# ScalarE rounds the upper halves of two sets of weight pieces that GpSimd rounded

### What does this kernel compute?

```python
x = x + _L0_cond_ref(...)   # adapter of 64 columns, then a layer norm
x = x + _L1_cond_ref(...)   # gated FFN, one expert per sequence and one shared
#   g = gelu(x @ wi0); l = x @ wi1; (g * l) @ wo, for the expert and for sWi0, sWi1, sWo
#   weights = softmax(relu(gate_in @ g0) @ g1), gate_in from the first token
#   expert_out * w0 + share_out * w1
x = x + _L2_cond_ref(...)   # y = x @ W[subject].T + b
x = x + _L3_cond_ref(...)   # h = gelu(x @ W1 + b1); concat(h @ W2 + b2, h @ We[subject] + be)
```

### Which lines change?

ScalarE's loop of layer 2 gets one more instruction at the end of each step of chunk 1: in steps 0 to 7 it rounds a piece of the fourth layer into `l3h`, in steps 8 to 15 a piece of the second expert into `eh`. GpSimd only subtracts for these pieces, each time after the rounding. The alignment asked for `l3h` and `l3l` goes from 64 to 128 bytes.

```diff
-ROW = 64
+ROW = 128
...
-            def lower_halves(q0, lo, hi):
+            def lower_halves(q0, lo, hi, rounded=None, cols=C1):
                 with pool.Fori(0, NF // SLOTS) as t:
                     for u in range(SLOTS):
-                        pool.wait_ge(hi_act, SLOTS * t + (q0 + u + 1))
+                        pool.wait_ge(hi_act, SLOTS * t + ((q0 if rounded is None else rounded) + u + 1))
...
-            def split_pieces(q0, n, hi, lo, cols, splits_before, freed=None):
...
-            pool.wait_ge(l0_x1, KB * NC)
-            split_pieces(Q_L3, NF, l3h, l3l, C3W, n)
-            n += NF
+            lower_halves(Q_L3, l3l, l3h, rounded=S1, cols=C3W)
             split_we(Q_WE0, n)
             n += 1
-            split_pieces(Q_E1, NF, eh, el, C1, n, freed=lambda j: (l1_down, j + (S1 * (CPB - 1) + 1)))
-            n += NF
+            lower_halves(Q_E1, el, eh, rounded=S1 + NF)
...
+            def upper_third(j):
+                q = Q_L3 + j
+                if j == 0:
+                    act.wait_ge(l0_x1, KB * NC)
+                act.wait_ge(raw_landed[q % SLOTS], 16 * (q // SLOTS + 1))
+                act.activation(l3h[:, j, 0:C3W], raw[:, q % SLOTS, 0:C3W], ACT.Copy).then_inc(hi_act, 1)
+
+            def upper_second_expert(j):
+                q = Q_E1 + j
+                act.wait_ge(l1_down, S1 + j + 1)
+                act.wait_ge(raw_landed[q % SLOTS], 16 * (q // SLOTS + 1))
+                act.activation(eh[:, j], raw[:, q % SLOTS], ACT.Copy).then_inc(hi_act, 1)
...
                     if is_chunk(i, 1) and s in WOVEN_L2:
                         WOVEN_L2[s](0)
+                    if is_chunk(i, 1):
+                        if s < NF:
+                            upper_third(s)
+                        else:
+                            upper_second_expert(s - NF)
```

More of the change, by code:

```diff
@@ L275, in split @@
                 return pool.tensor_tensor(lo, src, hi.bitcast(F32), ALU.subtract)
-            def lower_halves(q0, lo, hi):
+            def lower_halves(q0, lo, hi, rounded=None, cols=C1):
                 with pool.Fori(0, NF // SLOTS) as t:
                     for u in range(SLOTS):
-                        pool.wait_ge(hi_act, SLOTS * t + (q0 + u + 1))
+                        pool.wait_ge(hi_act, SLOTS * t + ((q0 if rounded is None else rounded) + u + 1))
                         at = bass.ds(SLOTS * t + u, 1)
-                        pool.tensor_tensor(lo[:, at].rearrange("p j n -> p (j n)"), raw[:, (q0 + u) % SLOTS],
-                                           hi[:, at].rearrange("p j n -> p (j n)").bitcast(F32),
+                        pool.tensor_tensor(lo[:, at, 0:cols].rearrange("p j n -> p (j n)"), raw[:, (q0 + u) % SLOTS, 0:cols],
+                                           hi[:, at, 0:cols].rearrange("p j n -> p (j n)").bitcast(F32),
                                            ALU.subtract).then_inc(pieces_split, 1)
-            def split_pieces(q0, n, hi, lo, cols, splits_before, freed=None):
[L288 to L298, removed]
             def split_we(q, splits_before):
```

### What does the profiler show before the change?

The page is one execution under the profiler, slowest core; times in us unless marked ns, Lnnn a source line. Parts: engine busy times, 40 slices in busy tenths (PEclk is TensorE's granted clock), DMA queues, the critical chain, the costliest instruction groups (busy, mean ns, idle before and its releaser), DMA issues.

```text
span 403.7 us, 5033 instructions
## 1 busy us (share of the span) xinstructions
PE 392.4 (97%) x1720; PEld 319.9 (79%) x1720; DVE 204.1 (51%) x321; ACT 175.0 (43%) x261; POOL 104.5 (26%) x76
## 2 busy tenths in 40 slices
PE   7999999999999699999999999999999999999996
PEld 5678877888888588888888888888888888888885
DVE  1465685266788843336543333467543333357522
ACT  3467564453244333354432333465432333465442
POOL 0337369307999950310200000400200000000000
PEclk9999999999999999999999999999999999999999
DMA  5857323001443300000100000000100000000101
GB/s 191 295 211 244 117 80 94 24 0 46 112 123 111 88 6 0 2 1 0 54 0 0 2 0 2 0 2 2 52 0 0 0 0 0 0 0 0 52 0 52
DMA packets 10594, 19.78 MB, mean 49 GB/s; under 512 B 3792, under 2 KB 5072, under 8 KB 10576
## 3 DMA queue, kind: packets, MB, share of 16 engines
q1 hardware_dynamic: 10432, 19.02, 14.9%
q10 hardware_dynamic: 144, 0.52, 0.4%
HBM read 17.45 MB, written 2.10 MB: 48 GB/s over the span
## 4 chain that ended last, share of the span: by engine, by line
PE 89%; DVE 5%; ACT 2%; issue 2%; SPq 1%; DMA 1%; DVEq 0%; ACTq 0%
PE ps L356 28%; PE ps L357 28%; PE ps L360 28%; PE ps L381 3%; PE ps L370 2%; DVE hid L752 1%; PE ps L397 1%; DVE xs L884 1%; DVE x2l L898 1%; DVE hl L757 1%; DVE z L719 1%; SPq L214 1%; DMA l0c<-l_c 1%; ACT hh L636 0%; DVE stats L709 0%
## 5 line engine op out<-in xcount | busy, mean ns | idle before, releaser
L752 DVE TENSOR_TENSOR hid<-ps,hid 128x512 f32<-128x512 f32 x64 | 44.1, 690 | 89.7 <-PE ps L360 79.3
L636 ACT ACTIVATE hh<-hid 128x512 fp32r<-128x512 f32 x64 | 40.4, 632 | 101.9 <-DVE hid L752 101.9
L757 DVE TENSOR_TENSOR hl<-hid,hh 128x512 fp32r<-128x512 f32 x64 | 56.1, 876 | 40.1 <-ACT hh L636 40.0
L632 ACT ACTIVATE hid<-ps 128x512 f32<-128x512 f32 x64 | 38.1, 596 | 54.7 <-PE ps L360 54.7
L849 DVE TENSOR_TENSOR hl<-hid,hh 128x512 fp32r<-128x512 f32 x32 | 23.1, 722 | 36.6 <-ACT hh L666 36.6
L356 PE MATMUL ps<-x1h,eh 128*128 128x512 f32 x96 | 37.6, 391 | 0.0
L360 PE MATMUL ps<-x1l,eh 128*128 128x512 f32 x96 | 37.4, 389 | 0.0
L357 PE MATMUL ps<-x1h,sl 128*128 128x512 f32 x96 | 37.4, 389 | 0.0
L356 PE MATMUL ps<-x1h,sh 128*128 128x512 f32 x96 | 37.4, 389 | 0.0
L360 PE MATMUL ps<-x1l,sh 128*128 128x512 f32 x96 | 37.3, 389 | 0.0
L357 PE MATMUL ps<-x1h,el 128*128 128x512 f32 x96 | 37.3, 389 | 0.0
(11 more groups left out here) (118 smaller groups left out, 785.4 us busy)
## 6 DMA issues: line engine op xcount, KB each, us to landing
raw<-l_e SPq DMA_DIRECT2D x16, 384.0 KB, 3.2
raw<-l_s SPq DMA_DIRECT2D x8, 384.0 KB, 3.2
z<-x_tok SPq DMA_DIRECT2D x4, 512.0 KB, 5.8
out<-xs SPq DMA_DIRECT2D x8, 256.0 KB, 2.1
raw<-l_w SPq DMA_DIRECT2D x8, 224.0 KB, 2.5
xs<-x SPq DMA_DIRECT2D x3, 512.0 KB, 4.9
xs<-x ACTq DMA_DIRECT2D x1, 512.0 KB, 3.4
g0s<-g SPq DMA_DIRECT2D x1, 512.0 KB, 3.7
```

Of the source, the lines that this page charges most:

```text
L632: act.activation(hid[:, s % 2], up[s % 2][:, 0], ACT.Gelu_apprx_tanh).then_inc(l1_gelu, 1)
L636: act.activation(hh[:, slot(i, s)], hid[:, s % 2], ACT.Copy).then_inc(l1_hi, 1)
L752: dve.tensor_tensor(hid[:, s % 2], up[s % 2][:, 1], hid[:, s % 2], ALU.mult).then_inc(l1_mul, 1)
L757: dve.tensor_tensor(hl[:, slot(i, s)], hid[:, s % 2], hh[:, slot(i, s)].bitcast(F32), ALU.subtract).then_inc(l1_split, 1)
```

### What were the times without the change?

| what | value |
|---|---|
| device time, median of 3 | 405.69 us (404.65 to 406.3) |
| the profiled execution's own time | 405.46 us |
| its span | 403.7 us |
| PE busy | 392.4 us (97%) |
| DVE busy | 204.1 us (51%) |
| ACT busy | 175.0 us (43%) |
| POOL busy | 104.5 us (26%) |
| chain that ended last, by engine | PE 89%, DVE 5%, ACT 2%, issue 2% |

### What was expected?

The prediction took TensorE to bound the kernel. x2l about 1.8 us earlier, plus part of the slow products' 1.5 us, made about 2.7 us of gain: 403.0 us, range 400.4 to 405.6.

### Faster or slower?

The kernel now needs 1.5% less time.

The kernel takes 399.66 us after the change (median of four, 399.12 to 401.06) against 406.0 us before: ratio 0.9848, 95% interval 0.9805 to 0.9892. The prediction, 403.0 us in a range of 400.4 to 405.6, had the direction right and less than half of the size.

A forecast was written before the change was run, and what follows sets the result against it.

The forecast's parts named there:

- TensorE loses time in one place: Chunk 1, before the third layer's first product: 3.44 us waiting for x2l, then 1.5 us of slow products; nearly 5 us winnable.
- GpSimd's subtraction still meets the first of the two mix operations: Step 6 of chunk 1: the meeting with VectorE's mix stays, so of 2.7 us excess about 1.4 goes.
- the excess around x2l: Behind step 7's piece, GpSimd splits the last fourth-layer weights while VectorE makes x2l: perhaps 1.5 us of excess goes.
- A subtraction takes 0.69 us alone: VectorE's 512-column subtraction without GpSimd beside it takes 0.69 us; beside GpSimd the x2l subtraction took 2.28 us.
- ScalarE pays about 1.1 us: Roundings of about 0.58 us stand before the gelus of steps 6 and 8, costing about 1.1 us on the same chain.
- x2l comes 1.8 us earlier: Net of VectorE's reduced excess and ScalarE's added roundings, x2l comes about 1.8 us earlier.
- Part of the slow products' 1.5 us goes: The eight half-clock products from the third layer's first: with a shorter stand, part of their extra 1.5 us goes.
- The alignment counts as nothing: 128-byte alignment in the fourth layer: no gain counted, since its products run no slower than the others.
- the way to the other side: ScalarE's in-order roundings delay gelus VectorE needs, contention stays: the wait grows 1.1 us and more, time about 407 us.

### Why the prediction had the direction right and the size wrong

The change made the kernel 6.3 us faster (406.0 to 399.66 us). The main cause: in steps 6 to 8 of chunk 1, where TensorE waits for VectorE's x2l (the lower half that the third layer needs), GpSimd's instructions hold VectorE up for much less time. TensorE's stand there fell from 3.44 to 0.57 us and the slow products behind it are gone: 4.40 of the 6.05 us by which the last product comes earlier in the trace. That GpSimd's instructions are the cause is shown by a run that moved nothing: the kernel before, with GpSimd made to wait until x2l was there before it started the second expert's pieces, took 399.35 us, and TensorE had no wait for x2l at all.

The prediction's sum was a gain of 2.7 us. Of the 3.35 us that it lacks against the 6.05 us of the trace, 1.1 lie in the stand, 0.6 in the slow products, 0.8 in the alignment, 0.3 at the gate's product and 0.5 at the start of the run. Step by step:

- **TensorE loses time in one place, 3.44 us of waiting for x2l and some 1.5 us of slow products behind it.** Right in the main: the traces give 2.90 us and 1.50 us of the gain there. A second, smaller place, the gate's product, was overlooked.
- **GpSimd's subtraction still meets the first of the two mix operations, so of their 2.7 us of excess about 1.4 goes.** The meeting came as forecast; the term was mis-sized. The pair went from 4.21 to 2.31 us, 1.90 less. The step left the operation that is met about its half of the excess, some 1.3 us, but VectorE is held only until the GpSimd instruction in hand ends. Before, that was one 768-column instruction of some 2 us after another; now it is one of 448 columns and 1.16 us. What is left of the excess is 0.90 us, over the 1.41 us that the pair took in the run in which GpSimd stood still there.
- **Of the excess around x2l, while GpSimd splits the last fourth-layer weights, perhaps 1.5 us goes.** Nearly: x2l and the subtraction between its halves lost 0.68 + 0.51 + 0.51 = 1.70 us. Step 7's subtraction, not counted, lost 0.27 us more (0.96 to 0.69).
- **A subtraction takes 0.69 us alone.** The figure is right, but in the row that it was read from (from 140.97 us on, before) GpSimd was at work: its instruction ended at 139.09 + 1.91 = 141.00 us, 0.03 us after VectorE's began. It is a meeting with almost nothing left of the GpSimd instruction, and it cost nothing.
- **ScalarE pays about 1.1 us, 0.58 us for a rounding.** About right: a rounding of 448 columns takes 0.56 us, and the gelus of steps 6 and 8 come 0.47 us later each against the instruction that they follow, 0.94 us in all.
- **Net, x2l comes 1.8 us earlier.** Too little, by the terms above: with the measured ones it is 1.90 + 1.70 + 0.27 - 0.94 = 2.93 us, which agrees with the 2.90 us that the stand lost.
- **Part of the slow products' 1.5 us goes.** All of it went. Behind the stand of 3.44 us the granted clock was at its half level, 0.50 from 140 to 142 us; behind 0.57 us it stayed at 1.00. It also did behind a stand of 1.0 us, in a run of the kernel after whose GpSimd did again the 16 additions that it had been spared. So the loss is not in proportion to the stand.
- **The alignment counts as nothing, as the fourth layer's products run no slower than the others.** Wrong, and this step failed outright, its reason too: the page before shows the groups with `l3h` as weights and `x3h` or `hh` as input at 397 and 396 ns, where the other weights' stand at 389 to 391, and the prediction passed over it. With the alignment alone changed these products went from 393 to 389 ns in the median, and the four passes of the fourth layer lost 0.78 us.
- Not in the sum: 0.32 us at the gate's product in step 5, whose input from VectorE was no longer late; and 0.50 us in the first layer and chunk 0's first steps. The latter isn't the change's: in the other kernels, none of which changes anything there, this offset lay between -0.1 and 0.8 us against the same trace of before.

Of the way to the other side, ScalarE's roundings did delay two gelus, by the amount feared, but the hold-up fell by four times that. How little the work as such matters is shown by the run that gave GpSimd its 16 additions back, paced by ScalarE's rounding: 400.24 us, 0.6 us above the change, of which its trace has 0.45 us at the stand. And with only the fourth layer's pieces moved to ScalarE, and the alignment as in the change, the kernel took 399.67 us: the second expert's pieces added nothing.

### What carries over to other kernels?

Where GpSimd and VectorE both read SBUF, look at the rows of both in the few microseconds that VectorE has to be on time, and price a meeting by what is left of the GpSimd instruction in hand, not by a share of the excess or of busy time. It can be enough to hold GpSimd back with one wait, if its work has slack: here that alone took the kernel to 399.35 us, where moving 22.5 us of rounding to another engine, with a change of alignment, took it to 399.66. A wait of TensorE that vanishes may give back the slow products behind it too, and a group of matmuls that is 1 to 2% longer than its like is worth a look at the alignment of its weights.

### What did the runs show of the hardware?

In the traces of all six kernels, 133 VectorE operations of 512 columns with both inputs in SBUF started while a GpSimd `tensor_tensor` ran. Of these 131 ended 0.54 to 0.67 us after the GpSimd instruction, whether they took 0.7 us or over 2 us. In the other two cases both began at the same time: VectorE's took 0.68 us, and GpSimd's 1.70 us instead of 1.15. Operations of 256 columns ended 0.28 us after, two of 1024 columns 1.08 us. With one input in PSUM, 512 columns took 0.66 to 0.75 us beside GpSimd.

A product with weights whose alignment was asked at 64 bytes (`l3h`, upper half by upper half) took 392 to 393 ns in the median and 389 ns at 128 bytes; what in the address does it was not tried.

TensorE's granted clock stayed at its full level, 2.4 GHz, after stands of 0.57 and 1.0 us in mid-run and stood at half, 1.2 GHz, after 3.44 us.
